# A software pipeline on one core: operations of the second layer in other places in each engine's order

## The edit

No arithmetic is changed. These operations stand elsewhere in their engine's order:

- VectorE: the update of the stream after attention (`attn`) goes from the end of a turn to the next turn, behind the low half of the square (`k2l`). The squares' sum of the second normalisation goes behind the first normalisation's application. The feed-forward's last product and the output's update (`vr`, `y`) go ahead; `vr` stands before `kv`, `y` behind it. The low half `hl` and the first normalisation's squares' sum go behind the second normalisation's statistics. The mixes `xr` and `xk` are made apart, `xr` earlier.
- GpSimd: the second normalisation's inverse root, and a wait for the scaled mean behind it, come before the next sample's presum.
- ScalarE: the square of the second normalisation goes behind the copies of the turned q and k; its modulation goes between the two halves of the sigmoids.
- TensorE: the sum of the exponentials (`esum`) goes behind the Wv products; the wait for `ln3.s_mean` covers only the second half of the out products; the second normalisation's spread goes ahead of the first two query products; the turn of the weighted sums goes between the two halves of the value products; the Wk products wait for one gate tile at a time.

```diff
 GpSimd, turn
                     norm_presum(pool, ln3, i3, xbs[:, r, :, :])
+                if 3 in live:
+                    norm_rstd(pool, ln3, i3, minus_half)
+                    pool.wait_ge(ln3.s_nmr, i3 + 1)
                 if -1 in live:
 ...
                     norm_presum(pool, ln0, ja, x)
-                if 3 in live:
-                    norm_rstd(pool, ln3, i3, minus_half)
 ScalarE, turn
+                if 1 in live:
+                    tokens_down(i1, r1, range(KT, 2 * KT))
                 if 3 in live:
                     act.wait_ge(s["attn"], i3 * KT + KT)
                     wait_reuse(act, s["h3"], i3 * KT)
                     norm_square(act, ln3, i3, xbs[:, r, :, :])
-                if 1 in live:
-                    tokens_down(i1, r1, range(KT, 2 * KT))
 ...
                 if 0 in live:
                     qk_sigmoid(i, r, range(KT))
+                if 3 in live:
+                    act.wait_ge(ln3.s_add, i3 + 1)
+                    wait_reuse(act, s["xk"], i3)
+                    for k in range(KT):
+                        modulated(cur3[:, :], h3[:, k, 1:T + 1], hx3, CB, SB, k).then_inc(s["h3"], 1)
 ...
                     act.copy(f2[:, :], flow_ps[0][:, 0:P]).then_inc(s["s2c"], 1)
-                if 3 in live:
-                    act.wait_ge(ln3.s_add, i3 + 1)
 ...
 VectorE, turn
                     dve.tensor_tensor(kl[:, :, :], xk[:, :, :], kh[:, :, :].bitcast(F32), ALU.subtract).then_inc(s["k2l"], 1)
+                if 3 in live:
+                    dve.wait_ge(s["xb"], i3 + 1)
+                    for m in range(KT):
+                        dve.wait_ge(s["proj"], i3 * KT + m + 1)
+                        dve.scalar_tensor_tensor(out=xbs[:, r, m, :], in0=out_ps[m][:, :],
+                                                 scalar=curs[:, r, GA * KT + m:GA * KT + m + 1], in1=xbs[:, r, m, :],
+                                                 op0=ALU.mult, op1=ALU.add).then_inc(s["attn"], 1)
 ...
-                if 3 in live:
-                    norm_presum_squares(dve, ln3, i3)
                 if 0 in live:
                     norm_apply(dve, ln0, i, x, qkv_ps)
+                if 3 in live:
+                    norm_presum_squares(dve, ln3, i3)
 ...
+                if 4 in live:
+                    dve.wait_ge(s["rg"], i4 * KT + KT)
+                    for m in range(KT):
+                        dve.wait_ge(s["v2"], i4 * KT + m + 1)
+                        last = dve.tensor_tensor(dx[:, m, :], mix_ps[m][:, :], rg[:, m, :], ALU.mult)
+                    last.then_inc(s["vr"], 1)
                 if 2 in live:
                     dve.wait_ge(s["kv_ps"], i2 + 1)
 ...
-                if 0 in live:
-                    dve.wait_ge(s["h0"], i * KT + KT)
-                    dve.wait_ge(s["hh"], i * KT + KT)
-                    dve.tensor_tensor(hl[:, :, :], h0[:, :, :], hh[:, :, :].bitcast(F32), ALU.subtract).then_inc(s["hl"], 1)
+                if 4 in live:
+                    dve.wait_ge(s["vr"], i4 + 1)
+                    dve.wait_ge(s["gb4"], i4 + 1)
 ...
+                    last.then_inc(s["y"], 1)
                 if 3 in live:
                     norm_stats(dve, ln3, i3, sums3_ps)
 ...
+                if 3 in live:
+                    norm_minus_mean(dve, ln3, i3)
+                if 0 in live:
+                    dve.wait_ge(s["h0"], i * KT + KT)
+                    dve.wait_ge(s["hh"], i * KT + KT)
+                    dve.tensor_tensor(hl[:, :, :], h0[:, :, :], hh[:, :, :].bitcast(F32), ALU.subtract).then_inc(s["hl"], 1)
                 if -1 in live:
                     norm_presum_squares(dve, ln0, ja)
-                if 3 in live:
-                    norm_minus_mean(dve, ln3, i3)
 ...
+                if 3 in live:
+                    dve.wait_ge(s["h3"], i3 * KT + KT)
+                    dve.tensor_tensor(dx[:, :, :], h3[:, :, 1:T + 1], h3[:, :, 0:T], ALU.subtract).then_inc(s["dx"], 1)
+                    dve.wait_ge(s["dx"], i3 + 1)
+                    mixed(xr, mur, "xr")
                 if 1 in live:
                     dve.wait_ge(s["s2t"], i1 + 1)
 ...
                 if 3 in live:
 ...
+                    mixed(xk, muk, "xk")
 TensorE, turn
                     norm_spread(pe, ln0, i, qkv_ps, ident)
-                if 2 in live:
-                    pe.wait_ge(s["es"], i2 + 1)
-                    wait_reuse(pe, s["attn"], i2 * KT)
-                    pe.matmul(out_ps[1][:, 0:H], ones, es[:, :], start=True, stop=True).then_inc(s["esum"], 1)
 ...
                     pe.wait_ge(s["k2l"], i4 + 1)
                     mix(i4, "Wv", kh, kl, "v2")
+                if 2 in live:
+                    pe.wait_ge(s["es"], i2 + 1)
+                    wait_reuse(pe, s["attn"], i2 * KT)
+                    pe.matmul(out_ps[1][:, 0:H], ones, es[:, :], start=True, stop=True).then_inc(s["esum"], 1)
 ...
                     pe.wait_ge(s["kv"], i2 + 1)
-                    if 3 in live:
-                        pe.wait_ge(ln3.s_mean, i3 + 1)
                     for g in range(KT):
                         if g == 1:
                             pe.wait_ge(s["rs"], i2 + 1)
+                            if 3 in live:
+                                pe.wait_ge(ln3.s_mean, i3 + 1)
 ...
+                if 3 in live:
+                    wait_reuse(pe, s["vr"], i3)
+                    norm_spread(pe, ln3, i3, mix_ps, ident)
                 if 0 in live:
                     pe.wait_ge(s["hl"], i + 1)
                     qk_products(i, range(KT))
-                if 3 in live:
-                    wait_reuse(pe, s["vr"], i3)
-                    norm_spread(pe, ln3, i3, mix_ps, ident)
 ...
+                if 0 in live:
+                    v_products(i, range(TT // 2))
                 if 1 in live:
                     pe.wait_ge(s["s2c"], i1 + 1)
                     pe.transpose(flow_ps[1][:, 0:P], f2[:, :], ident).then_inc(s["s2t"], 1)
                 if 0 in live:
-                    v_products(i)
+                    v_products(i, range(TT // 2, TT))
 ...
                     pe.wait_ge(s["kl"], i3 + 1)
-                    pe.wait_ge(s["rg"], i3 * KT + KT)
-                    mix(i3, "Wk", kh, kl, "k_ps")
+                    mix(i3, "Wk", kh, kl, "k_ps", "rg")
```

More of the change, by code:

```diff
@@ L1380, in turn @@
                     act.copy(f2[:, :], flow_ps[0][:, 0:P]).then_inc(s["s2c"], 1)
-                if 3 in live:
-                    act.wait_ge(ln3.s_add, i3 + 1)
-                    wait_reuse(act, s["xk"], i3)
-                    for k in range(KT):
-                        modulated(cur3[:, :], h3[:, k, 1:T + 1], hx3, CB, SB, k).then_inc(s["h3"], 1)
                 if 2 in live:
@@ L1444, in _, with mixed @@
                               bc(pb[:, :].unsqueeze(1), [P, NS, KT]), ALU.mult).then_inc(s["gp"], 1)
+            def mixed(dst, mu, done):
+                for k in range(KT):
+                    last = dve.scalar_tensor_tensor(out=dst[:, k, :], in0=dx[:, k, :], scalar=mu[:, k:k + 1],
+                                                    in1=h3[:, k, 0:T], op0=ALU.mult, op1=ALU.add)
+                last.then_inc(s[done], 1)
             def turn(i, r, live):
@@ L1460, in turn @@
                                       ALU.mult).then_inc(s["vc"], 1)
+                if 0 in live:
+                    norm_apply(dve, ln0, i, x, qkv_ps)
                 if 3 in live:
                     norm_presum_squares(dve, ln3, i3)
-                if 0 in live:
-                    norm_apply(dve, ln0, i, x, qkv_ps)
                 if 2 in live:
@@ L1473, in turn @@
                                       bc(bd[:, :].unsqueeze(1), [P, KT, P]), ALU.mult).then_inc(s["kv"], 1)
-                if 0 in live:
-                    dve.wait_ge(s["h0"], i * KT + KT)
-                    dve.wait_ge(s["hh"], i * KT + KT)
-                    dve.tensor_tensor(hl[:, :, :], h0[:, :, :], hh[:, :, :].bitcast(F32), ALU.subtract).then_inc(s["hl"], 1)
+                if 4 in live:
+                    dve.wait_ge(s["vr"], i4 + 1)
+                    dve.wait_ge(s["gb4"], i4 + 1)
+                    for m in range(KT):
+                        last = dve.scalar_tensor_tensor(out=xbs[:, r4, m, :], in0=dx[:, m, :], scalar=gb4[:, m:m + 1],
+                                                        in1=xbs[:, r4, m, :], op0=ALU.mult, op1=ALU.add)
+                    last.then_inc(s["y"], 1)
                 if 3 in live:
@@ L1496, in turn @@
                     dve.reciprocal(sis[:, r1, :, :, :].rearrange("p t a (g e) -> p t (a g) e", e=HG), by_head(flow_ps[1])).then_inc(s["si"], 1)
[L1497 to L1509, removed]
                 if 3 in live:
@@ L1597, in qk_products, with v_products @@
                     mm.then_inc(s["qk_ps"], 1)
-            def v_products(i):
-                for t in range(TT):
+            def v_products(i, ts):
+                for t in ts:
                     tok = slice(t * P, (t + 1) * P)
```

(4 more changed lines are left out.)

## What the kernel has to compute

```python
sa, ca, ga, sb, cb, gb = modulation(c)                 # one row for each sample
h = layernorm(x) * (1 + ca) + sa
q, k, v = split(h @ qkv_w.T + qkv_b);  q, k = sigmoid(q), sigmoid(k)
sink_in = 1 / sum((q+EPS) * (k.sum(tokens)+EPS));  source_out = 1 / sum((k+EPS) * (q.sum(tokens)+EPS))
sink    = sum((q+EPS) * ((k*source_out).sum(tokens)+EPS)) + EPS
source  = clip(sum((k+EPS) * ((q*sink_in).sum(tokens)+EPS)) + EPS, -1, 1)
kv  = k.T @ (v * softmax(source) * T)
out = (q * sink_in) @ kv * sigmoid(sink)
x = x + ga * (out @ proj_w.T + proj_b)
h = layernorm(x) * (1 + cb) + sb
prev = shift_by_one_token(h)
xr, xk = mu_r * h + (1-mu_r) * prev, mu_k * h + (1-mu_k) * prev
x = x + gb * sigmoid(xr @ W_r.T) * (relu(xk @ W_k.T)**2 @ W_v.T)
```

## Baseline

| what | value |
|---|---|
| median of 3 runs | 2299.95 us (2298.8 to 2301.47) |
| profiled execution: own time, span | 2300.25 us, 2298.5 us |
| TensorE (PE) busy | 2127.3 us, 93% of the span |
| VectorE (DVE) busy | 1417.2 us, 62% |
| ScalarE (ACT) busy | 1062.8 us, 46% |
| GpSimd (POOL) busy | 659.8 us, 29% |
| mean granted TensorE clock | 0.96 |
| second layer, 1700 to 2100 us (ten full turns) | TensorE busy 94 to 96 us of each 100, VectorE 70 to 73, clock 0.97 to 0.98 |
| end of the second layer, 2200 to 2298 us | TensorE busy 57.55 of 98 us, VectorE 51.19, clock 0.75 |

### Profiler output for the unedited kernel

One profiled execution on the slowest core, in us unless ns is written; L12 is line 12 of the kernel. 1 busy time (PEld: TensorE's weight loads), 2 busy tenths in 40 slices (PEclk: granted clock), 3 DMA queues, 4 the chain that ended last, 5 costly groups with the idle time before them and its releaser, 6 DMA issues. The chain is left out here.

```text
span 2298.5 us, 30432 instructions
## 1 busy us (share of the span) xinstructions
PE 2127.3 (93%) x11280; PEld 1726.2 (75%) x11280; DVE 1417.2 (62%) x2620; ACT 1062.8 (46%) x1687; POOL 659.8 (29%) x460
## 2 busy tenths in 40 slices
PE   5899999999999999999999999983899999999865
PEld 5778878788788877887888778763677777777754
DVE  5466665666566666665666666542466777766664
ACT  4344444434444444344444444422556666565532
POOL 1123333333233333323333323231122323232211
PEclk8799999999999999999999999996999999999987
DMA  5000000000000000000000000001010111111000
GB/s 168 10 1 19 10 10 19 10 10 10 10 19 10 10 19 10 10 10 10 19 10 10 19 1 19 1 10 62 28 47 29 47 37 46 37 45 38 19 37 19
DMA packets 17983, 54.68 MB, mean 24 GB/s; under 512 B 3392, under 2 KB 3904, under 8 KB 17856
## 3 DMA queue, kind: packets, MB, share of 16 engines
q10 hardware_dynamic: 11520, 41.95, 5.2%
q1 hardware_dynamic: 6336, 11.06, 1.5%
HBM read 36.23 MB, written 16.78 MB: 23 GB/s over the span
## 5 line engine op out<-in xcount | busy, mean ns | idle before, releaser
L533 POOL TENSOR_TENSOR a_silu<-a_silu,a_route_w_spread 128x512 f32<-128x512 f32 x128 | 180.8, 1412 | 612.8 <-ACT a_silu L432 612.8
L432 ACT ACTIVATE a_silu<-a_bank 128x512 f32<-128x512 f32 x256 | 152.6, 596 | 319.1 <-PE a_bank L995 303.9
L537 POOL TENSOR_TENSOR a_act_sum<-a_silu 128x512 f32<-128x512 f32 x128 | 177.6, 1388 | 237.5 <-DVE a_silu L800 237.5
L443 ACT CAST a_act_sum_hi<-a_act_sum 128x512 fp32r<-128x512 f32 x128 | 79.0, 617 | 295.8 <-POOL a_act_sum L537 295.1
L792 DVE TENSOR_TENSOR a_silu<-a_bank,a_silu 128x512 f32<-128x512 f32 x128 | 88.3, 690 | 115.8 <-PE a_bank L52 115.8
L806 DVE TENSOR_TENSOR a_act_sum_lo<-a_act_sum,a_act_sum_hi 128x512 fp32r<-128x512 f32 x128 | 87.7, 685 | 103.6 <-ACT a_act_sum_hi L443 103.5
L796 DVE TENSOR_TENSOR a_act_lo<-a_silu,a_act_hi 128x512 fp32r<-128x512 f32 x128 | 122.1, 954 | 46.3 <-ACT a_act_hi L436 46.3
L800 DVE TENSOR_TENSOR a_silu<-a_bank,a_silu 128x512 f32<-128x512 f32 x128 | 87.5, 684 | 75.6 <-PE a_bank L995 74.4
L50 PE MATMUL a_bank<-a_h_hi,a_Wg_hi 128*128 128x512 f32 x256 | 112.9, 441 | 4.3 <-DVE mod L857 4.3
L993 PE MATMUL a_bank<-a_u_hi,a_B_hi 128*128 128x512 f32 x256 | 108.3, 423 | 0.0
L50 PE MATMUL a_bank<-a_h_hi,a_Wu_hi 128*128 128x512 f32 x256 | 102.7, 401 | 0.2 <-DVE a_silu L800 0.2
(11 more groups left out here) (341 smaller groups left out, 5979.8 us busy)
## 6 DMA issues: line engine op xcount, KB each, us to landing
a_x<-in_x ACTq DMA_DIRECT2D x16, 512.0 KB, 3.5
mid<-a_x ACTq DMA_DIRECT2D x16, 512.0 KB, 2.6
b_x<-mid ACTq DMA_DIRECT2D x16, 512.0 KB, 3.3
b_x_back<-mid ACTq DMA_DIRECT2D x16, 512.0 KB, 3.3
out<-b_x_back ACTq DMA_DIRECT2D x16, 512.0 KB, 2.6
a_route_w_spread<-in_wmod SPq DMA_DIRECT2D x4, 256.0 KB, 3.6
a_silu<-in_Wg SPq DMA_DIRECT2D x2, 512.0 KB, 4.6
a_silu<-in_wmod SPq DMA_DIRECT2D x4, 256.0 KB, 3.4
```

Of the source, the lines that this page charges most:

```text
L432: act.activation(sg[:, j, :], gate_ps[:, :], ACT.Silu).then_inc(s["silu"], 1)
L533: pool.tensor_tensor(sg[:, 1, :], sg[:, 1, :], rwbs[:, p, 1, :], ALU.mult).then_inc(s["sw"], 1)
L537: pool.tensor_tensor(cb[:, :], sg[:, 0, :], sg[:, 1, :], ALU.add).then_inc(s["comb"], 1)
```

## A guess before measuring

TensorE was taken to bound the second layer. Over 11 full turns, 1.4 us each give 15 us; the drain gives 5 us less 2 us. The sum, 18 us, leads to 2282 us, range 2265 to 2299 us.

## On the chip

Faster: a run takes 2.6% less time than it did.

The changed kernel takes 2241.36 us (median of 4 runs, 2239.0 to 2242.89) against 2299.38 us before. The ratio is 0.9741, with a 95% interval of 0.9729 to 0.9754: 58 us less, where 18 us were forecast. The profiled execution after the change has a span of 2241.2 us.

The account below looks back on a forecast made before the run.

Parts of the forecast that it names:

- three waits of TensorE: Second layer, full turns: waits for the stream's update (0.5 us), gates (0.3) and mean (0.9) are acted on, 1.7 us a turn.
- The new wait of 0.9 us a turn for the inverse root: Full turns: GpSimd's inverse root, 1.02 us, lies open where it was hidden; 0.9 us new wait leaves 0.8 us direct gain.
- The clock: Out products, 3.25 us in one turn and 2.02 in the next: fewer waits win half the difference, 0.6 us a turn.
- The drain: Before the spread, TensorE waits 9.4 us for the feed-forward's last product; made earlier, it saves 5 us.
- The 2 us charged for the later update of the stream: Drain, at each turn's start: 2 us given back because the stream's update comes later.
- The way to the other side: Late statistics chain opens 2.5 us wait a turn against 1.7 saved, no clock or drain gain: about 2309 us; slower, chance 0.11.

## Looking back

### Why the prediction had the direction and a third of the size

**The main cause.** TensorE bounds the second layer, and in full turns the new orders let it run without a wait: 36.6 us a turn, where 38.4 and 40.0 us had alternated. That is 31 of the 57 us between the two profiled spans: 18 us of waits and 13 us of TensorE's busy time, most of it in turns that had been at a granted clock of 0.96 or 0.92. The drain gives 21 us and the fill 5 us. Against the 18 us of the forecast, the 40 us more are some 10 us for a charged wait that did not come, 6 us for the clock, 18 us in the drain and 5 us in the fill.

**What bounds the kernel** was read rightly: three waits of TensorE, of 0.9 us a turn for the second normalisation's statistics, 0.5 us for the stream's update and 0.3 us for the gates, and all three are gone. Each was shown apart. With the update of the stream and what goes with it changed alone, the kernel took 2275.8 us and only the 0.5 us wait left the list; with the statistics' part alone (the feed-forward's last product and output ahead, the low half behind the statistics, the spread ahead, the narrower wait for the mean) it took 2265.1 us and only the 0.9 us wait left; with all but the late part (the second modulation and `xr` ahead, the value products in two pieces, the gates by tile) it took 2255.2 us and the 0.3 us wait was back.

**The new wait of 0.9 us a turn for the inverse root did not come.** This step failed. The prediction had seen that the statistics no longer stand behind the low half of the modulated input, and that only half of the out products wait for the mean. Still it concluded, because the output's update now stands before the statistics and the spread comes ahead of the query products, that GpSimd's inverse root lies open before the spread (the products that lay inverse root and scaled mean out along the tokens). It did not set the place of the statistics against that of the out products. In a traced full turn after the change the statistics start at 1819.39 us, 0.24 us after the out products began; these last 2.17 us, and the inverse root and the scaled mean, ready at 1821.24 us, are made under them. How much of this is due to the low half's later place (it takes 1.2 us and had itself waited for ScalarE), to the narrower wait or to GpSimd's order is not shown, since none of them was put back alone. With the spread put back between the query products the kernel took 2260.6 us, 19 us more: the query products then waited 1.2 us a turn for the low half. So the spread ahead was a gain, since it fills that time, and not a cost.

**The clock was half counted.** The prediction took back 0.6 us a turn, half of the 1.23 us by which the out products differ between two turns. A slow turn was busy 1.7 us longer as a whole, and 12.9 us in 11 turns, or 1.2 us a turn, came back. That the clock follows the waits, as the prediction assumed, is not what the runs show. With the stream's part alone TensorE still waited 1.24 us a turn and all full turns of its trace ran at 1.00; with the late part left out it waited 0.34 us a turn and four of 11 ran at 0.96. What the traces show before the falls differs. In the kernel before and in the one without the late part it is narrow work, sums of a single output column and products that fill a quarter of the array: in the kernel before with the wait of 0.9 us behind it, in each of the six slow turns, and once more without a wait (at 2085 us); without the late part with no listed wait, in all four. With the feed-forward's product put back it is a wait of 4.6 us. The same narrow work stands in the turns at 1.00 as well, so what decides when the clock falls stays open. The Trainium skill, "TensorE: Matmul & The Clock Gate", Part 1, says that the clock has two states, set by how busy the array has recently been; the trace agrees on the states, since stretches of 2 us show 0.50, which is 1.2 GHz, and 1.00, which is 2.4 GHz.

**The drain was sized at 3 us net and gave 21.** This is the largest miss, and a term mis-sized: the prediction looked at one wait, 9.4 us for the feed-forward's product, and took 5 us of it; 6.9 us of it went. In the drain few samples are live and little work is left to hide the chain of a sample: the wait for the low half of the mix fell from 19.6 to 14.4 us, the waits for the stream's update (2.3 us) and for the gates (1.9 us) went, and 5 us are busy time of TensorE, at a mean granted clock of 0.84 instead of 0.82. The list of waits before the change had shown the 19.6 us as its largest entry. The 2 us charged for the later update of the stream appear in no wait of the drain. By undoing one thing at a time, the feed-forward's product with the output's update is worth 6.9 us of the drain, the stream's part 3.4, the late part 2.7 and the place of the spread 2.1; the wait for the low half of the mix is back at 18.7 us when the late part alone is left out. The remaining 6 us or so no run assigns to one move. The gain while the pipeline fills, 4.9 us, was not in the sum at all; 2.8 us of it are one wait for the statistics in the last filling turn.

**The way to the other side** was a chain of update, square and squares' sum that comes too late for the sums. It did not happen: the view lists no wait of TensorE in the full turns. A way to the other side existed elsewhere: with the feed-forward's last product and the output's update alone put back behind the inverse of the flows, the spread waited 4.6 us a turn for the PSUM bank that this product reads, the clock was at 0.96 or 0.92 in every full turn, and the kernel took 2315.6 us, 0.7% more than before. The prediction had that product's earlier place only as a small term of the drain, though the spread ahead of the query products pays 4.6 us a turn without it.

**The parts do not add.** Alone, the stream's part brings 23 us and the statistics' part 33 us; together, without the late part, they bring 43 us. In the traces either alone already brings all full turns to 1.00, so that gain is counted twice in the sum, and with both, but without the late part, four of the full turns fall to 0.96 again. The late part, put on top, brings the last 14 us.

### What to carry to other kernels

Here one engine was busy 95% of a steady turn, and its list of waits held 18 us of a gain of 57 us. So add what the same instructions lose at the lower clock, found by comparing turns with equal instruction counts, and size the fill and the drain by themselves, from their own lists of waits. Before charging a wait to an operation that moves ahead, follow every result that it needs to its new place in all the orders; moves that look like costs alone can be what makes another one free. And an order that fits this tightly is fragile: one product and the update behind it, put back to their old place, cost 74 us.

### What was not expected of the hardware

VectorE and GpSimd instructions that overlap take longer here than alone. The timeline of the changed kernel shows an addition and a tiny product on VectorE beside the GpSimd operations that run at the time:

```profile
1821.47 2.15 POOL L89 TENSOR_TENSOR b_ln_xs<-b_x 128x512 f32<-128x512 f32 x1 [0.42 <-DVE b_ln_rstd L127]
1822.40 1.78 DVE L106 TENSOR_TENSOR b_ln_xs<-b_normed 128x512 f32<-128x512 f32 x1
1835.90 2.40 POOL L1279 TENSOR_TENSOR b_mix_k_lo<-b_mix_k,b_mix_k_hi 128x1024 fp32r<-128x1024 f32 x1 [9.97 <-ACT b_mix_k_hi L1405]
1837.03 1.29 DVE L114 TENSOR_TENSOR b_ln_mm<-b_ln_stat 128x4 f32<-128x4 f32 x1
```

In the same kernel L106 also took 0.69 us and L114 0.16 us; here L114 ends with the GpSimd operation beside it (1838.32 and 1838.30 us), and L106 0.56 us behind it. GpSimd's L89, 1.27 us in an undisturbed place of the kernel before, took 3.95 us elsewhere in that kernel (from 1821.93 us) while VectorE ran one operation after the other, and 2.15 us here, where it begins 0.22 us behind VectorE's low half (1821.25 to 1822.47 us) and ends 1.15 us after it. The profile's times for GpSimd are rough. The Trainium skill, "SBUF — State Buffer", section "Who interferes with whom", says that a VectorE instruction with two inputs in SBUF contends with a GpSimd instruction that reads SBUF, and that the order of issue decides which of them blocks; the trace agrees, in either order, down to an operation on four elements a partition that lasts 1.29 us. None of these delays ended a wait of TensorE in a full turn of the changed kernel.

The other surprise is the clock that falls to 0.50 for some 3 us without a listed wait ahead of it, behind a run of narrow products, in the kernel that had all of the change but the second modulation and `xr` ahead, the split value products and the gates by tile; and that the changed kernel, with the same narrow products and no listed waits, stays at 1.00 through all full turns.
